# A late attention stage whose score operands are picked on chip by one-hot products

### Which function is being tuned?

```python
xn = _layernorm(x, axis=-1)
q = (x @ wq.T).reshape(B, T, H, HD).transpose(0, 2, 1, 3)
k = (x @ wk.T).reshape(B, T, HKV, HD).transpose(0, 2, 1, 3)
v = (x @ wv.T).reshape(B, T, HKV, HD).transpose(0, 2, 1, 3)
q = _apply_rope(q, cos, sin)    # pairs: x1 * c - x2 * s, x1 * s + x2 * c
k = _apply_rope(k, cos, sin)
scores = jnp.einsum('bhtd,bhsd->bhts', q, k) / math.sqrt(HD)   # k repeated 4 times, then the causal mask
attn = jax.nn.softmax(scores, axis=-1)
y = jnp.einsum('bhts,bhsd->bhtd', attn, v)
s = y @ wo.T
w1_q, w2_q = absmean_quant(w1), absmean_quant(w2)   # sign(w) where |w| >= 0.7 of the mean of |w|, else 0
g = _silu(_gelu(xn @ w1_q.T + b1) @ w2_q.T + b2)
x = x + s * g
```

### What was edited?

The projections in project_qkv give the products for q and k twice, the second time with the halves of the rows exchanged, so that the rotation is two multiplications and one addition on 128 partitions. The rotated halves stay in SBUF. One-hot matrices, cut from the identity, pick each head's rows into the stacked form by matmul; ScalarE writes the results from PSUM into ks (which now lies in the memory of x) and qt, and its bias adds the two constant rows. The DRAM scratch of q and k, the loads from it, the tables of zeros and units, four memsets and the reordering copies of q are gone, and qt alone serves both score products. The split of the projection weights moves from layer_norm to project_qkv, in four chunks. The last four ternary loads are issued in project_qkv, since layer_norm's xn and xt lie in their buffers. The scores for the maxima start at step 4 of the feed-forward part in place of 8. Below, the lines taken out of project_qkv are not repeated.

```diff
+def load_ternary(sp, m, n):
+
+    k, w = divmod(n, 2)
+    sp.dma_start(m.stage[w][:, k], m.ternary[w * PIECES + k]).then_inc(m.staged[n], 16)
...
-        xn = sb("xn", [P, NJ, D])
-        xt = sb("xt", [P, NJ, 2, D], F16)
+        if first:
+            xn = sb("xn", [P, NJ, D])
+            xt = sb("xt", [P, NJ, 2, D], F16)
+        else:
+            flat = lambda x: x[:, STAGED_FIRST // 2:].rearrange("p k c d -> p (k c d)")
+            xn = flat(m.stage[0]).rearrange("p (j d) -> p j d", d=D)
+            xt = flat(m.stage[1]).bitcast(F16).rearrange("p (j a d) -> p j a d", a=2, d=D)
...
-                sp.dma_start(wqkv[:, :, :], m.d["wqkvT"].rearrange("(c p) n -> p c n", p=P)).then_inc(w_loaded, 16)
+                for c in range(DC):
+                    sp.dma_start(m.wqkv[:, c], m.d["wqkvT"][c * P:(c + 1) * P].rearrange("p (t n) -> p t n", t=WQ)).then_inc(m.wqkv_loaded[c], 16)
                 sp.dma_start(m.cos1[:, :], m.d["cos1"]).then_inc(m.angles_loaded, 16)
                 sp.dma_start(m.sin1[:, :], m.d["sin1"]).then_inc(m.angles_loaded, 16)
 
-                for n in range(2 * PIECES):
-                    k, w = divmod(n, 2)
-                    sp.dma_start(m.stage[w][:, k], m.ternary[w * PIECES + k]).then_inc(m.staged[n], 16)
+                for n in range(STAGED_FIRST):
+                    load_ternary(sp, m, n)
...
-            if not first:
-                dve.wait_ge(w_hi, 1)
-                dve.scalar_tensor_tensor(m.wqkv_lo[:, :, :], wqkv[:, :, :], WS, m.wqkv_hi[:, :, :], ALU.mult, ALU.subtract)
...
-                if j == NJ // 2 and not first:
-                    act.wait_ge(w_loaded, 16)
-                    act.activation(m.wqkv_hi[:, :, :], wqkv[:, :, :], ACT.Copy, scale=WS).then_inc(w_hi, 1)
...
+Q_TILES = H1 // HKV
+WQ = Q_TILES + 2
+WT = P + P // 2
...
+        turned_by = sb("turned_by", [P, 2, TT])
+        rot = sb("rot", [P, 2, TT])
+        k_halves = sb("k_halves", [P, 2, T], F16)
+        q_halves = sb("q_halves", [P, 2, Q_TILES, QN], F16)
+        one = sb("one", [P, HKV, 2 * HD + P], F16)
+        two = m.w2[:, EARLY // 2 * DC:, :].rearrange("p c d -> p (c d)")[:, 0:HKV * (HD + P)].rearrange(
+            "p (h n) -> p h n", h=HKV)
+        bias = sb("bias", [P, 1])
...
+        units = [("k", 0), ("k", 1)] + [("q", j) for j in range(Q_TILES)]
         UN = len(units)
+        SORTS = 2 * HKV
+        V_BANK = 4
...
         @block.sync
         def _(sp):
...
+            sp.dma_start(bias[:, :], m.d["unit_rows"]).then_inc(bias_loaded, 16)
+            for r in range(NB):
+                for i in range(2):
+                    at = (r % 4) * QT + i * OWN
+                    sp.dma_start(m.x_own[at:at + OWN, r // 4, :], m.x[i * CHUNK:i * CHUNK + OWN, r, :]
+                                 ).then_inc(m.own_loaded, 16)
+            for n in range(STAGED_FIRST, 2 * PIECES):
+                load_ternary(sp, m, n)
+            sp.dma_start(m.far[:, :, :], m.d["far"]).then_inc(m.far_loaded, 16)
...
         @block.scalar
         def _(act):
+            def high(n):
+                act.wait_ge(rotated, n + 1)
+                act.activation(half_of(n, 0), rot[:, n % 2, 0:cols(n)], ACT.Copy).then_inc(hi_done, 1)
+
+            for c in range(DC):
+                act.wait_ge(m.wqkv_loaded[c], 16)
+                act.activation(w_hi[:, c, :, 0:P], m.wqkv[:, c], ACT.Copy, scale=WS)
+                act.activation(w_hi[:, c, :, P:WT], m.wqkv[:, c, :, 0:WT - P], ACT.Copy, scale=WS).then_inc(w_high, 1)
             for n in range(UN):
...
+                high(n)
+            act.wait_ge(bias_loaded, 16)
+            act.wait_ge(m.own_loaded, 16 * 2 * NB)
+            for e in range(SORTS):
+                act.wait_ge(sorted_mm, e + 1)
+                pair = m.bank[:, e % 2 * 2:e % 2 * 2 + 2, :].rearrange("p b n -> p (b n)")
+                if e < HKV:
+                    act.activation(m.ks[:, e, :], pair, ACT.Identity, bias=bias[:, :]).then_inc(sorted_done, 1)
+                else:
+                    act.activation(m.qt[:, e - HKV].rearrange("p r (h q) -> p r h q", h=REP),
+                                   pair.rearrange("p (h r q) -> p r h q", h=REP, q=QT), ACT.Copy).then_inc(sorted_done, 1)
             for i in range(2):
...
         @block.vector
         def _(dve):
+            for c in range(DC):
+                dve.wait_ge(w_high, c + 1)
+                dve.scalar_tensor_tensor(w_lo[:, c, :, 0:P], m.wqkv[:, c], WS, w_hi[:, c, :, 0:P], ALU.mult, ALU.subtract)
+                dve.scalar_tensor_tensor(w_lo[:, c, :, P:WT], m.wqkv[:, c, :, 0:WT - P], WS, w_hi[:, c, :, P:WT], ALU.mult,
+                                         ALU.subtract).then_inc(w_low, 1)
             dve.tensor_copy(m.xqh[:, :, :].rearrange("p c (k s) -> p c k s", s=OWN), own(m.xh)).then_inc(own_copied, 1)
             dve.tensor_copy(m.xql[:, :, :].rearrange("p c (k s) -> p c k s", s=OWN), own(m.xl)).then_inc(own_copied, 1)
 
...
+            def rotate(n):
                 dve.wait_ge(m.angles_loaded, 32)
                 dve.wait_ge(proj, n + 1)
+                if n:
+                    dve.wait_ge(rotated, n)
+                for x, (product, table) in enumerate(zip(products(n), (m.cos1, m.sin1))):
+                    ins = dve.tensor_tensor(like(n, turned_by[:, x, 0:cols(n)]), product, angles(n, table), ALU.mult)
+                ins.then_inc(mults, 1)
+                dve.wait_ge(mults, n + 1)
                 if n >= 2:
...
+                    dve.wait_ge(lo_done, n - 1)
+                dve.tensor_tensor(rot[:, n % 2, 0:cols(n)], turned_by[:, 0, 0:cols(n)], turned_by[:, 1, 0:cols(n)],
+                                  ALU.add).then_inc(rotated, 1)
+
+            def low(n):
+                dve.wait_ge(hi_done, n + 1)
+                dve.tensor_tensor(half_of(n, 1), rot[:, n % 2, 0:cols(n)], half_of(n, 0), ALU.subtract).then_inc(lo_done, 1)
 
             quantise(dve, m, 0)
             for n in range(UN):
...
+                rotate(n)
+                if n:
+                    low(n - 1)
+            low(UN - 1)
+            for n in range(1, EARLY):
                 quantise(dve, m, n)
...
+            each = m.ident16[:, :].rearrange("p (i h d) -> p h i d", i=2, h=HKV)
+            to = lambda x, at: x[:, :, at:at + HD].rearrange("p h (i d) -> p h i d", i=2)
+            pool.memset(one[:, :, :], 0.0).then_inc(zeroed, 1)
+            pool.memset(two[:, :, :], 0.0).then_inc(zeroed, 1)
+            pool.wait_ge(zeroed, 2)
+            pool.tensor_copy(to(one, 2 * HD), each).then_inc(picked, 1)
+            pool.tensor_copy(to(two, HD), each).then_inc(picked, 1)
+            pool.tensor_copy(to(two, 2 * HD), each).then_inc(picked, 1)
...
+            def project(n):
+                kind, u = units[n]
+                tile = Q_TILES if kind == "k" else u
+                for i in range(2):
+                    out = m.bank[:, 2 * u + i, :] if kind == "k" else m.bank[:, 4 + u, i * QN:(i + 1) * QN]
                     for c in range(DC):
...
+                        if n == 0 and i == 0:
+                            pe.wait_ge(w_low, c + 1)
+                        ws = slice(i * P // 2, i * P // 2 + P)
+                        xs = (m.xh, m.xl) if kind == "k" else (m.xqh, m.xql)
+                        x_hi, x_lo = (x[:, c, u * TT:(u + 1) * TT] if kind == "k" else x[:, c, :] for x in xs)
+                        mm = split_product(pe, out, w_hi[:, c, tile, ws], w_lo[:, c, tile, ws], x_hi, x_lo,
+                                           c == 0, c == DC - 1)
+                mm.then_inc(proj, 1)
+
+            def values(t):
+                i, j = divmod(t, 4)
+                if t == 0:
+                    pe.wait_ge(mults, 4)
+                for c in range(DC):
+                    tok = slice(t * P, (t + 1) * P)
+                    mm = split_product(pe, m.bank[:, V_BANK + i, j * P:(j + 1) * P], m.xh[:, c, tok], m.xl[:, c, tok],
+                                       w_hi[:, c, Q_TILES + 1, 0:P], w_lo[:, c, Q_TILES + 1, 0:P], c == 0, c == DC - 1)
+                if j == 3:
+                    mm.then_inc(v_mm, 1)
+
+            def sort(e):
+
+                if e == 0:
+                    pe.wait_ge(picked, 3)
+                if e >= 2:
+                    pe.wait_ge(sorted_done, e - 1)
+                if e < HKV:
+                    pe.wait_ge(lo_done, 2)
+                    for half in range(2):
+                        out = m.bank[:, e % 2 * 2 + half, :]
+                        pe.matmul(out, two[:, e, 0:P], k_halves[:, 0, half * TT:(half + 1) * TT], start=True, stop=False)
+                        mm = pe.matmul(out, one[:, e, 2 * HD:2 * HD + P], k_halves[:, 1, half * TT:(half + 1) * TT],
+                                       start=False, stop=True)
+                else:
+                    tile, first = divmod((e - HKV) * REP, HKV)
+                    pe.wait_ge(lo_done, 2 + tile + 1)
+                    for r in range(REP):
```

(140 more changed lines are left out.)

41 lines of the change are left out of this document (5 added, 36 removed).

### What does the profiler show before the change?

How to read it: one execution, slowest core, us unless ns; L and a number is a source line. 1 busy time by engine, 2 the same in 40 slices (tenths; PEclk the granted TensorE clock), 3 DMA queues, 4 the chain that set the end, 5 groups by cost and what they waited for, 6 DMA issues and landing times. The chain is left out here.

```text
span 777.6 us, 11674 instructions; the slowest of 8 cores (763.5 to 777.6 us)
## 1 busy us (share of the span) xinstructions
PE 570.2 (73%) x4397; PEld 352.7 (45%) x4397; DVE 466.3 (60%) x770; ACT 352.9 (45%) x506; POOL 320.9 (41%) x238
## 2 busy tenths in 40 slices
PE   0499947798888886987979988820159072878996
PEld 0476423564655645655555655500136041433443
DVE  5575983557555563665636647405869583976433
ACT  1535462854645545464654754503330140125673
POOL 1245357448366574554845746330216630110000
PEclk9799987999999998999989999965559585998999
DMA  7599306398988889889897998553492165010000
GB/s 228 150 294 218 109 1 164 81 223 174 229 187 204 200 195 231 184 168 257 184 221 192 226 239 177 100 68 112 123 366 94 41 74 81 1 56 2 4 2 28
DMA packets 48286, 114.47 MB, mean 147 GB/s; under 512 B 8896, under 2 KB 12608, under 8 KB 43840
## 3 DMA queue, kind: packets, MB, share of 16 engines
q1 hardware_dynamic: 33888, 79.05, 35.7%
q0 software_dynamic: 14336, 34.61, 25.7%
HBM read 90.14 MB, written 22.97 MB: 145 GB/s over the span
## 5 line engine op out<-in xcount | busy, mean ns | idle before, releaser
L744 POOL DMA_INDIRECT sum_scratch<-ex_y,m_places x64 | 112.7, 1760 | 141.2 <-issue 101.8
L733 POOL DMA_INDIRECT ex_xg<-rows_scratch,m_tokens x64 | 84.3, 1318 | 19.7 <-issue 13.8
L885 DVE COPY ex_xT<-bank 128x1024 f16<-128x1024 f16 x32 | 22.1, 692 | 99.5 <-PE bank L1049 99.5
L878 DVE SCALAR_TENSOR_TENSOR ex_wl<-m_ex_stage,ex_wh 128x2048 f16<-128x2048 f32 x32 | 74.0, 2312 | 9.7 <-ACT ex_wh L792 9.7
L60 PE MATMUL bank<-ex_xT,ex_wh 128*128 128x256 f16 x256 | 73.2, 286 | 1.7 <-ACT ex_relu L804 0.9
L61 PE MATMUL bank<-ex_xT,ex_wh 128*128 128x256 f16 x256 | 73.0, 285 | 0.0
L62 PE MATMUL bank<-ex_xT,ex_wl 128*128 128x256 f16 x256 | 73.0, 285 | 0.0
L792 ACT ACTIVATE ex_wh<-m_ex_stage 128x2048 f16<-128x2048 f32 x32 | 60.9, 1904 | 18.3 <-DMA m_ex_stage<-in_WE 14.3
L1049 PE MATMUL bank<-m_ident,ex_xg 128*128 128x128 f16 x512 | 40.9, 225 | 33.1 <-DMA ex_xg<-rows_scratch,m_tokens 21.3
L1832 DVE TENSOR_REDUCE m_mx<-bank 128x1 f32<-128x512 f32 (+2 forms) x96 | 48.1, 552 | 16.1 <-PE bank L1934 12.8
L798 ACT ACTIVATE ex_xT<-bank 128x1024 f16<-128x1024 f16 x32 | 32.6, 1017 | 51.8 <-PE bank L1049 51.8
(11 more groups left out here) (280 smaller groups left out, 1496.0 us busy)
## 6 DMA issues: line engine op xcount, KB each, us to landing
m_ex_stage<-in_WE SPq DMA_DIRECT2D x34, 1024.0 KB, 10.8
m_x<-in_x SPq DMA_DIRECT2D x16, 256.0 KB, 6.6
la_side<-in_w1T SPq DMA_DIRECT2D x16, 256.0 KB, 6.2
la_side<-in_w2T SPq DMA_DIRECT2D x16, 256.0 KB, 6.1
m_stage<-in_w1T SPq DMA_DIRECT2D x4, 1024.0 KB, 15.0
m_stage<-in_w2T SPq DMA_DIRECT2D x4, 1024.0 KB, 16.2
rows_scratch<-ln_xt SPq DMA_DIRECT2D x8, 256.0 KB, 2.3
sum_scratch<-rt_acc SPq DMA_DIRECT2D x1, 2048.0 KB, 8.7
```

What stands on the lines that cost most here:

```text
L733: pool.indirect_dma_start(xg[:, t % XR, :], None, m.rows_dram, bass.IndirectOffsetOnAxis(ap=m.tokens[:, t:t + 1], axis=0)).then_inc(gather ...
L744: pool.indirect_dma_start(m.sum_dram, bass.IndirectOffsetOnAxis(ap=m.places[:, at:at + 1], axis=0), y[:, i % 2, half, :], None, compute_op ...
L878: dve.scalar_tensor_tensor(wl[:, i % WR, :], stage[:, i % SR, :], WS, wh[:, i % WR, :], ALU.mult, ALU.subtract).then_inc(w_lo, 1)
```

### How fast was the old version?

| what | value |
|---|---|
| time, median of 3 (lowest to highest) | 774.23 us (773.14 to 799.57) |
| the profiled execution's own time | 779.49 us |
| its span on the slowest core, the one profiled | 777.6 us |
| spans of the 8 cores | 763.5 to 777.6 us |
| TensorE busy | 570.2 us (73%) |
| VectorE busy | 466.3 us (60%) |
| ScalarE busy | 352.9 us (45%) |
| GpSimd busy | 320.9 us (41%) |

### What did the forecast say?

From 571 to 701 us nothing was bounded by work alone: TensorE waited for rotated halves and their loads. Maxima starting 27 us earlier, part given back, the end unchanged: 774.2 - 25, about 749 us, range 738 to 764.

### Faster or slower?

New time over old: 0.9657, so faster.

The kernel with the change takes 746.42 us (median of four runs, 746.17 to 748.75), the kernel before 773.14 us beside it (median of three, 772.96 to 774.23); the ratio is 0.9657 with a 95% interval of 0.9631 to 0.9684, so 27 us less.

What follows compares the result with a forecast made beforehand.

Steps and rivals of the forecast that it cites:

- the shift the prediction counted on: Attention_and_ffn: the row maxima can start near 635 us in place of 661.8 us, 27 us earlier.
- VectorE's last two ternary pieces: Start of attention_and_ffn: VectorE makes them in about 9 us, and then nothing holds the maxima.
- the maxima then start near step 4: Feed-forward part of attention_and_ffn: the row maxima can start near this step, about 635 us.
- spreading the maxima over nine steps: Feed-forward part: nine steps in place of five give part back; the maxima end near 675 us in place of 701.
- the rest stays: End of the kernel, after the maxima: the last 76 us stay as they are.
- brings nothing: Project_qkv: the block itself gains nothing; attention_and_ffn starts at 622 to 623 us, where it was 621 us.
- TensorE's first projection: Start of project_qkv: put at about 576 us, with only the first chunk of the weight split ahead of TensorE.
- the block's length: Project_qkv: from about 576 us to the start of attention_and_ffn at 622 to 623 us.
- the weight split: Leaves layer_norm, where VectorE's part was 3.35 us; returns in chunks, only the first ahead of TensorE.
- Its sum of columns: TensorE in project_qkv: 94,208 columns, 44 us, where 49,152 columns took 23.2 us at 0.47 ns each.
- TensorE pays for the missing round trip: Project_qkv: the DRAM trip goes, but TensorE's matmuls grow from 23.2 us to 44 us.
- a granted clock near 0.6: Rival, added matmuls in project_qkv: as after an idle stretch, 44 us become 68; time 773 us, no change.

### Why was the prediction right?

**The main cause.** The kernel is 27 us faster because the row maxima start earlier: the stacked score operands no longer have to be loaded from DRAM behind the end of project_qkv. Before, 40.4 us passed from the start of attention_and_ffn to the first maximum, with the change 14.1 us (medians of eight cores). The late part of the kernel, from layer_norm on, took 223.9 us before and 196.2 us with the change. With the DRAM trip, its memsets and copies and the old start of the maxima at step 8 put back, and everything else as changed, it took 223.0 us. With the picking kept and only the start put back to step 8 it took 203.1 us. So, undone in this order, 6.9 us come from the start at step 4 and 19.9 us from operands that are there in time, which that start needs as well. The earlier first maximum is the shift the prediction counted on, at 27 us; it was 29.1 us.

**The front of attention_and_ffn.** The prediction said that VectorE's last two ternary pieces take about 9 us and that the maxima then start near step 4 of the feed-forward part, 12 to 13 us behind the block's start. The two pieces took 8.7 us on the slowest core, and the maxima started 14.1 us behind the block's start. What VectorE waited for last, 5.3 us, was TensorE's first score product of that step. So the stretch from the block's start to the first maximum came out 1 to 2 us longer than it said.

**Given back, and the end.** It said that spreading the maxima over nine steps gives a little back, and that the rest stays: 27 us less at the first maximum, 26 us less at the end of the first 64, 25 us in all. Measured: 29.1 us at the first maximum, 28.0 us at the end of the 64, and 27.7 us at the end. One reading was off by one: the instruction that ended at 701.3 us before is the 65th maximum, already mixed with the scores proper. The 64th ended at 698.1 us, ahead of the feed-forward result:

```profile
696.47 1.66 DVE L1832 TENSOR_REDUCE m_mx<-bank 128x1 f32<-128x256 f32 x3 [0.61 <-PE bank L1934]
698.05 1.28 DVE L1871 TENSOR_TENSOR m_ffn<-bank,tf_b 128x512 f32<-128x512 f32 x2
```

The 65th also came 28.0 us earlier, so the sum does not change.

**The step that was mis-sized: project_qkv "brings nothing".** The prediction put TensorE's first projection at 576 us where it had been 577.9 us, 2 us less, and the block's length at 46.5 us where it had been 43 us, so attention_and_ffn 1 to 2 us later. Measured from the start of the late part, the first projection came at 19.4 us in place of 24.3 us, 4.9 us earlier, and the block took 45.2 us; attention_and_ffn began 3.0 us earlier. The term was the weight split: with all of it back in layer_norm the first projection came 5.8 us later and the late part grew by 5.7 us. In the trace before, VectorE's part took 3.35 us and ScalarE's 2.76 us, and both stood ahead of the first projection; the prediction counted about 2 us for them. The line of ScalarE:

```profile
563.24 2.76 ACT L189 ACTIVATE m_wqkv_hi<-ln_wqkv 128x3072 f16<-128x3072 f32 x1 [0.46 <-DMA ln_wqkv<-in_wqkvT]
```

So the total fits as well as it does in part by luck: this step was some 4 us too pessimistic and the next one, to the first maximum, 1 to 2 us too optimistic. With the DRAM trip put back the earlier start would have been worth little: attention_and_ffn began 4.5 us earlier than before the change and the late part was 0.9 us shorter, because there the maxima wait for the loads.

**The reason given for the block's length was only half of it.** Its sum of columns, 94,208 at 0.47 ns or 44 us, agrees with the trace (from 566.1 to 610.4 us on the slowest core). But the claim that TensorE pays for the missing round trip hardly holds: with 16,384 columns of picking left out, at 0.43 ns each (0.22 us for 512) about 7 us, the block ended 1.3 us earlier and the late part was no shorter (196.2 us both times). VectorE's five ternary pieces, which the change moved behind the rotations, end at 63.0 to 63.1 us from the start of the late part either way. With no picking at all, the DRAM trip in its place, attention_and_ffn began 1.6 us earlier than with the change (63.1 against 64.6 us). So the whole picking costs 1.6 us of the block, because VectorE would have held its end there anyway.

**What the prediction had as the risk.** It named a granted clock near 0.6 for the added matmuls. It was 0.87 and then 1.00: TensorE had waited 3.8 us in front of the first of them, and worked on from there. A matmul of 512 columns took 0.43 us up to 572 us, which is the 1.2 GHz level, and 0.22 us from there on, the 2.4 GHz level.

**What the round trip was not.** The trip's stores can be hidden: with the trip back but the rotations ahead of the ternary work, the last store was issued 16 us before the block's end, and the loads began only behind that end and took 35 us. With eight of the twelve loads issued before that end and the zeros written by ScalarE, the kernel took 756.5 us with the trip still in it, and its late part 207.4 us. So 15.6 of 26.8 us were to be had by the place of the loads and of the zeros, which stood behind a block's end that other work set, and a start of the maxima one step earlier; how the 15.6 us divide among these was not measured. The other 11.2 us stayed with the trip, where VectorE still waited 9.4 us for the loads and the maxima started at step 7. Whether all twelve loads before the block's end would bring more was not tried, so it is not shown that all of the 11.2 us need the picking.

### What carries over to other kernels?

Before counting what a detour through DRAM costs, find what it waits behind. Here the loads landed 14 us earlier once most of them were issued ahead of the end of a block that other work set. Reordering rows across partitions by one-hot matmuls costs little (here 1.6 us for 32,768 columns) where TensorE and the engine that empties PSUM have to wait for a third engine anyway; look for that third engine first, and price the added columns only against it. When work moves to an idle engine, look at what the busy engines do meanwhile: here three comparisons of VectorE took 4 to 7 us longer beside memsets on an otherwise idle GpSimd.

### What did the runs show of the hardware?

A GpSimd memset stops some VectorE instructions and not others. While GpSimd wrote zeros, the comparison of a ternary piece (128x2048, float32 to float16) took 8.03, 7.57 and 5.64 us in place of 1.28 us, each ending 1.1 us after the memset that ran when it started; the scalar_tensor_tensor of the same size between them, started during a memset, kept its 2.35 us. With the same zeros written by ScalarE, both kept their times. The Trainium skill, page "SBUF — State Buffer", section "Who interferes with whom", says that VectorE in a two-port performance mode, which tensor_scalar can enter, and GpSimd take a shared pair of ports as a lock for the whole instruction, while a VectorE instruction with two SBUF inputs contends only with a GpSimd instruction that reads SBUF. By that rule the comparison, if it runs in such a mode, waits for a memset, which reads nothing, and the other does not, and these traces agree.

Zeros on 64 partitions of 16 KB took VectorE 3.47 us, ScalarE 7.03 us and GpSimd 7.5 us (7.9 to 8.0 us where a comparison of VectorE was still running at its start). VectorE's memsets in a row started 4.3 to 4.4 us apart, so four of them cost it more than four times 3.47 us.

Twelve loads of 128 KB that spread 8-row groups over partitions, with two broadcast rows of 256 KB and a small table, took 35 us at mostly 43 to 77 GB/s, where loads of 1 MB, in part with stores beside them, ran at 264 to 399 GB/s on the same queue of the same core.
